# A recommender forward pass: three fields' embedding rows fetched by single DMAs from SyncE and ScalarE, high parts made by VectorE, the last chunks reordered

### What does this kernel compute?

```python
lin = bias + x_num @ w_num + lin_cat[fid, x_cat].sum(axis=1)
vn = x_num[:, :, None] * v_num[None, :, :]
vc = v_cat[fid, x_cat]
v = jnp.concatenate([vn, vc], axis=1)
sum_v = v.sum(axis=1)
interactions = 0.5 * (sum_v * sum_v - (v * v).sum(axis=1)).sum(axis=1, keepdims=True)
deep_in = jnp.concatenate([x_num, vc.reshape(vc.shape[0], -1)], axis=1)
h = jax.nn.relu(deep_in @ W1 + b1)      # 1677 -> 1024
h = jax.nn.relu(h @ W2 + b2)            # -> 512
h = jax.nn.relu(h @ W3 + b3)            # -> 256
deep_out = h @ Wo + bo
return lin + interactions + deep_out
```

### What does the change do?

Two more fields, 23 of tile 2 and 22 of tile 3, leave GpSimd's gathers, so that three are fetched row by row: SyncE issues 288 of the 384 rows (from the start on, after a few loads), ScalarE the other 96, in bursts of four between its other work in tiles 1 to 3. Rows are addressed by a byte offset into a separate copy of each field's table. The weights from item 4 on, the numeric inputs and the constants are issued by ScalarE. From tile 1's chunk 4 on VectorE makes the high part itself, except for tile 3's last two chunks. VectorE's interaction sums come in three pieces. In tile 3 the second-last chunk's products all stand ahead of the last chunk's transpose, and two bias products move ahead of the last chunk's products.

```diff
+LATE = [(2, 2 * LATE_CHUNK + 1), (3, 2 * LATE_CHUNK + 1), (3, 2 * LATE_CHUNK)]
+SP_ROWS = 2 * P + STACK
+ACT_BURST = 4
+ACT_CHUNKS = CHUNKS + 4
...
+        def late_numbers(eng, n0, count):
+            numbers = [eng.alloc_register(f"late{n}") for n in range(n0, n0 + count)]
+            eng.load(numbers, late_cols[0:1, n0:n0 + count])
+            return numbers
+        def late_row(eng, n, number):
+            i, p = n // P, n % P
+            tile, field = LATE[i]
+            a = field % 2
+            where = bass.ds(eng.snap(number, donate=True), ROW_BYTES)
+            to = g[p:p + 1, CHUNKS + LATE_TILES.index(tile), a * ROW:(a + 1) * ROW]
+            eng.dma_start(to.bitcast(U8), late_bytes[field][:, where]).then_inc(late_in[i], 16)
+            eng.free_register(number)
...
-            for i in range(8, ITEMS):
-                weight(i)
-            sp.wait_ge(late_ready, LATE)
-            late_rows(0, LATE * P)
+            sp.wait_ge(late_ready, 1)
+            for n0 in range(0, SP_ROWS, STACK):
+                for k, number in enumerate(late_numbers(sp, n0, STACK)):
+                    late_row(sp, n0 + k, number)
...
+            def weight(i):
+                act.wait_ge(lo_made, 2 * (i - RING + 1))
+                act.dma_start(raw[:, i % RING, :], weights[i]).then_inc(raw_in[i % RING], 16)
...
             for c in range(CHUNKS):
                 x_high(0, c)
+                weight(c + RING)
                 if c + 2 <= W1_ITEMS + 1:
                     high_part(c + 2)
...
+                for j in range(1, GROUPS - 2):
+                    rows_by_act()
+                    squares(t, j)
+                    rows_by_act()
...
             def x_low(t, c):
                 n = t * CHUNKS + c
-                dve.wait_ge(xhi_done, n + 1)
+                if not high_by_act(t, c):
+                    dve.wait_ge(l1_done, n - SLOTS + 1)
+                    dve.wait_ge(xt_done, n + 1)
+                    dve.tensor_copy(x_hi[:, n % SLOTS, :], xt(n)).then_inc(xhi_dve, 1)
+                x_high_made(dve, t, c)
...
                 for c in range(8, CHUNKS - 1):
-                    step(t, c)
+                    if t < LAST or c < CHUNKS - 2:
+                        step(t, c)
+                if t == LAST:
+                    layer1_a(t, CHUNKS - 2)
+                    layer1_b(t, CHUNKS - 2)
+                    turn_rows(t, CHUNKS - 1)
+                    pe.wait_ge(relu2, LAST)
+                    for acc, at in parts:
+                        pe.matmul(acc, pick, num_r[:, at:at + QUARTER], start=True, stop=False)
                 layer1_last(t)
```

More of the change, by code:

```diff
@@ L10 @@
 I32 = mybir.dt.int32
+U8 = mybir.dt.uint8
 ALU = mybir.AluOpType
@@ L17 @@
 ROW = K + 1
+ROW_BYTES = 4 * ROW
 BATCH = 512
@@ L43, with deepfm_kernel @@
 SLOTS = 3
-LATE = 1
 LATE_CHUNK = CHUNKS - 2
-LATE0 = 2 * LATE_CHUNK + 2 - LATE
+LATE = [(2, 2 * LATE_CHUNK + 1), (3, 2 * LATE_CHUNK + 1), (3, 2 * LATE_CHUNK)]
+LATE_TILES = [2, 3]
+SP_ROWS = 2 * P + STACK
+ACT_BURST = 4
+ACT_CHUNKS = CHUNKS + 4
+LATE_FIELDS = [2 * LATE_CHUNK, 2 * LATE_CHUNK + 1]
 def chunks_of(j):
     return 2 * j, min(2 * j + 2, CHUNKS)
-def deepfm_kernel(nc, x_cat, late_cat, table, numeric, row_consts, weights, out):
+def deepfm_kernel(nc, x_cat, late_cat, table, late_tables, numeric, row_consts, weights, out):
     with ExitStack() as ctx:
@@ L66, in deepfm_kernel @@
         cat = sb("cat", [P, TILES, FIELDS], I32)
-        wrap = sb("wrap", [P, TILES * FIELDS])
         field_base = sb("field_base", [P, TILES, FIELDS], I32)
         rows = sb("rows", [P, TILES, FIELDS], I32)
-        g = sb("g", [P, CHUNKS + 1, 2 * ROW])
-        late_row = sb("late_row", [1, LATE * P], I32)
+        g = sb("g", [P, CHUNKS + len(LATE_TILES), 2 * ROW])
+        late_cols = sb("late_cols", [1, len(LATE) * P], I32)
         ident = sb("ident", [P, P])
         ident_r = sb("ident_r", [P, P], F32R)
-        raw = sb("raw", [P, RING, H1])
         w_hi = sb("w_hi", [P, ITEMS, H1], F32R)
         w_lo = sb("w_lo", [P, ITEMS, H1], F32R)
+        raw = sb("raw", [P, RING, H1])
+        out_rows = raw[0:LAST, 0, 0:P]
+        out_last = raw[0:1, 0, P:2 * P]
         num_r = sb("num_r", [P, NCOLS], F32R)
@@ L89, in deepfm_kernel @@
         junk_h3 = sb("junk_h3", [P, H3], BF16)
-        junk_fm = sb("junk_fm", [P, K], BF16)
+        junk_fm = junk_h3[:, 0:K]
         field_sum = sb("field_sum", [P, 2, GROUPS, ROW])
@@ L109, in deepfm_kernel @@
         x_sq = hidden[0:STACK, NX0:NX0 + BATCH]
-        late_wrap = num_terms[:, :, :].rearrange("p t v -> p (t v)")[0:1, 0:LATE * P]
-        out_rows = raw[0:LAST, 0, 0:P]
-        out_last = raw[0:1, 0, P:2 * P]
+        sums_flat = field_sum[:, :, :, :].rearrange("p t j v -> p (t j v)")
+        late_wrap = sums_flat[0:1, 0:len(LATE) * P]
+        wrap = sums_flat[:, GROUPS * ROW:GROUPS * ROW + TILES * FIELDS]
         acc1 = [ps(f"acc1_{i}", [P, HALF]) for i in range(2)]
@@ L128, in deepfm_kernel @@
         late_ready = sem("late_ready")
-        late_in = sem("late_in")
+        late_in = [sem(f"late_in{i}") for i in range(len(LATE))]
         late_pool_in = sem("late_pool_in")
@@ L132, in deepfm_kernel @@
         consts_in = sem("consts_in")
-        raw_in = [sem(f"raw_in{s}") for s in range(RING)]
+        raw_in = [sem(f"raw_in{i}") for i in range(RING)]
         rows_in = [sem(f"rows_in{c}") for c in range(CHUNKS)]
@@ L151, in deepfm_kernel @@
         xt_done = sem("xt_done")
-        xhi_done = sem("xhi_done")
+        xhi_act = sem("xhi_act")
+        xhi_dve = sem("xhi_dve")
         xlo_done = sem("xlo_done")
@@ L191, in is_late @@
         def is_late(t, c):
-            return t == LAST and c == LATE_CHUNK
+            return t in LATE_TILES and c == LATE_CHUNK
         def slot_of(t, c):
-            return CHUNKS if is_late(t, c) else c
+            return CHUNKS + LATE_TILES.index(t) if is_late(t, c) else c
         def slots_of(t, j):
@@ L205, in linear, with high_by_act, n_of, x_high_made @@
             return g[:, slots_of(t, j), 0:2 * ROW:2 * ROW - 1]
+        def high_by_act(t, c):
+            return n_of(t, c) < ACT_CHUNKS or (t == LAST and c >= CHUNKS - 2)
+        def n_of(t, c):
+            return t * CHUNKS + c
+        def x_high_made(eng, t, c):
+            n = n_of(t, c)
+            if n < ACT_CHUNKS:
+                eng.wait_ge(xhi_act, n + 1)
+            elif high_by_act(t, c):
+                eng.wait_ge(xhi_act, ACT_CHUNKS + c - (CHUNKS - 2) + 1)
+            else:
+                eng.wait_ge(xhi_dve, n - ACT_CHUNKS + 1)
         def chunk_landed(eng, t, c):
             if is_late(t, c):
-                eng.wait_ge(late_in, 16 * LATE * P)
-                if LATE == 1:
+                for i, (tile, _) in enumerate(LATE):
+                    if tile == t:
+                        eng.wait_ge(late_in[i], 16 * P)
+                if t == 2:
                     eng.wait_ge(late_pool_in, 16)
@@ L213, in chunk_landed @@
                 eng.wait_ge(rows_in[c], 32 * (t + 1))
+        def late_numbers(eng, n0, count):
[10 more added lines that the diff above has]
+            eng.free_register(number)
+        late_bytes = {f: late_tables[f].rearrange("v k -> (v k)").bitcast(U8).rearrange("(a b) -> a b", a=1)
+                      for f in LATE_FIELDS}
         @block.sync
@@ L217, in _ @@
             by_tile = x_cat.rearrange("(t p) f -> p t f", p=P)
[L219 to L230, removed]
@@ L232, in _ @@
             sp.dma_start(cat[:, 0, :], x_cat[0:P, :]).then_inc(cat_in[0], 16)
-            weight(0)
-            weight(1)
-            weight(2)
+            sp.dma_start(late_cols[:, :], late_cat).then_inc(late_cat_in, 16)
+            sp.dma_start(raw[:, 0, :], weights[0]).then_inc(raw_in[0], 16)
+            sp.dma_start(raw[:, 1, :], weights[1]).then_inc(raw_in[1], 16)
+            sp.dma_start(raw[:, 2, :], weights[2]).then_inc(raw_in[2], 16)
             sp.dma_start(cat[:, 1:TILES, :], by_tile[:, 1:TILES, :]).then_inc(cat_in[1], 16)
-            sp.dma_start(late_row[:, :], late_cat).then_inc(late_cat_in, 16)
@@ L238, in _ @@
[L238 to L255, removed]
@@ L257, in _ @@
-            for i in range(8, ITEMS):
-                weight(i)
-            sp.wait_ge(late_ready, LATE)
-            late_rows(0, LATE * P)
+            sp.dma_start(raw[:, 3, :], weights[3]).then_inc(raw_in[3], 16)
+            sp.wait_ge(late_ready, 1)
+            for n0 in range(0, SP_ROWS, STACK):
+                for k, number in enumerate(late_numbers(sp, n0, STACK)):
+                    late_row(sp, n0 + k, number)
             by_rows = out.rearrange("(t b) o -> t (b o)", b=P)
@@ L288, in _ @@
                             pool.wait_ge(summed, 2 * ((t - 1) * GROUPS + c // 2 + 1))
-                    for a in range(2 - LATE if late else 2):
+                    for a in range(2):
+                        if late and (t, 2 * c + a) in LATE:
+                            continue
```

(107 more changed lines are left out.)

### What did one profiled run look like?

One profiled execution on the slowest core, in us unless ns is written; L12 is line 12 of the kernel. 1 busy time (PEld: TensorE's weight loads), 2 busy tenths in 40 slices (PEclk: granted clock), 3 DMA queues, 4 the chain that ended last, 5 costly groups with the idle time before them and its releaser, 6 DMA issues.

```text
span 149.5 us, 2446 instructions
## 1 busy us (share of the span) xinstructions
PE 132.3 (88%) x647; PEld 103.2 (69%) x647; DVE 77.8 (52%) x221; ACT 60.5 (40%) x162; POOL 98.2 (66%) x110
## 2 busy tenths in 40 slices
PE   0329579998989999999999999997999999889994
PEld 0127356766767788787777788765778887668982
DVE  2515967999687892074375042433470424334723
ACT  4516356897569650222360142223610513125130
POOL 3777777777777777777777777777777777720000
PEclk9999999999999999999999999999999999999999
DMA  4986999899796343242243333332243332320000
GB/s 124 351 271 97 194 207 301 257 218 288 212 281 183 27 30 31 27 28 29 30 27 31 27 27 29 28 29 27 28 30 31 26 27 27 27 21 4 0 0 0
DMA packets 6951, 13.57 MB, mean 91 GB/s; under 512 B 2805, under 2 KB 2938, under 8 KB 6938
## 3 DMA queue, kind: packets, MB, share of 16 engines
q0 software_dynamic: 3296, 3.43, 25.1%
q1 hardware_dynamic: 3642, 9.98, 21.9%
HBM read 13.41 MB, written 0.00 MB: 90 GB/s over the span
## 4 chain that ended last, share of the span: by engine, by line
PE 44%; POOL 22%; DMA 14%; issue 10%; DVE 7%; ACT 1%; POOLq 1%
POOL g L290 22%; DMA g<-in_table,rows 9%; PE acc L727 6%; PE acc L730 6%; PE acc L720 6%; DMA raw<-in_weights 4%; DVE w_lo L468 4%; PE acc L793 3%; PE acc L790 3%; PE acc L789 3%; PE xt_ps L698 2%; PE ht_ps L780 1%; PE acc L811 1%; DMA cat<-in_x_cat 1%; DVE num_r L474 1%
## 5 line engine op out<-in xcount | busy, mean ns | idle before, releaser
L290 POOL DMA_INDIRECT g<-in_table,rows x103 | 97.4, 945 | 32.9 <-issue 28.7
L496 DVE TENSOR_TENSOR x_lo<-xt_ps,x_hi 128x128 fp32r<-128x128 f32 x52 | 15.0, 289 | 46.7 <-ACT x_hi L311 46.3
L311 ACT ACTIVATE x_hi<-xt_ps 128x128 fp32r<-128x128 f32 x52 | 14.3, 275 | 54.3 <-PE xt_ps L698 54.0
L727 PE MATMUL acc<-w_lo,x_hi 128*128 128x512 f32 x90 | 32.6, 443 | 0.0
L720 PE MATMUL acc<-w_hi,x_hi 128*128 128x512 f32 x90 | 29.1, 404 | 0.0
L730 PE MATMUL acc<-w_hi,x_lo 128*128 128x512 f32 x90 | 28.6, 400 | 0.0
L698 PE MATMUL xt_ps<-ident,g 128*128 128x128 f32 x52 | 14.7, 283 | 8.6 <-DMA g<-in_table,rows 8.4
L299 ACT ACTIVATE w_hi<-raw 128x1024 fp32r<-128x1024 f32 x18 | 19.0, 1057 | 6.7 <-DMA raw<-in_weights 6.6
L730 PEld LDWEIGHTS acc<-w_hi,x_lo 128*128 128x128 f32 x90 | 17.1, 191 | 4.2 <-DVE x_lo L496 0.2
L468 DVE TENSOR_TENSOR w_lo<-raw,ht_ps 128x512 fp32r<-128x512 f32 x25 | 16.5, 683 | 6.6 <-PE ht_ps L690 5.4
L720 PEld LDWEIGHTS acc<-w_hi,x_hi 128*128 128x128 f32 x90 | 16.6, 191 | 3.7 <-ACT x_hi L311 0.6
(11 more groups left out here) (130 smaller groups left out, 169.8 us busy)
## 6 DMA issues: line engine op xcount, KB each, us to landing
raw<-in_weights SPq DMA_DIRECT2D x18, 512.0 KB, 4.9
g<-in_table SPq DMA_DIRECT2D x128, 0.3 KB
g<-in_table,rows POOLq DMA_INDIRECT x103, 3.4
hidden<-in_numeric SPq DMA_DIRECT2D x2, 108.1 KB, 6.1
consts<-in_row_consts SPq DMA_DIRECT2D x1, 129.0 KB, 6.8
hidden<-in_numeric SPq DMA_DIRECT2D x1, 100.1 KB, 7.5
cat<-in_x_cat SPq DMA_DIRECT2D x1, 39.0 KB, 5.7
cat<-in_x_cat SPq DMA_DIRECT2D x1, 13.0 KB, 1.7
```

What stands on the lines that cost most here:

```text
L290: pool.indirect_dma_start(g[:, slot_of(t, c), a * ROW:(a + 1) * ROW], None, table, bass.IndirectOffsetOnAxis(rows[:, t, 2 * c + a:2 * c + ...
L311: act.activation(x_hi[:, n % SLOTS, :], xt(n), ACT.Copy).then_inc(xhi_done, 1)
L496: dve.tensor_tensor(x_lo[:, n % SLOTS, :], xt(n), x_hi[:, n % SLOTS, :].bitcast(F32), ALU.subtract).then_inc(xlo_done, 1)
L727: pe.matmul(acc[:, :], x_hi[:, n % SLOTS, :], w_lo[:, c, w], start=False, stop=False)
```

### How long did it take before?

| what | value |
| --- | --- |
| time, median of 3 runs | 151.34 us (151.31 to 151.76) |
| the profiled execution: its time, its span | 151.31 us, 149.5 us |
| busy: PE, DVE, ACT, POOL | 132.3, 77.8, 60.5, 98.2 us |
| granted TensorE clock, whole span | 1.00 |
| ScalarE's high part of one weight item (x18) | 1.06 us |
| ScalarE's high part, VectorE's low part of one input chunk (x52 each) | 0.28 and 0.29 us |
| the instruction alone of one of SyncE's row DMAs (x128) | 0.225 us |

### Faster or slower?

Slower: a run takes 7.7% more time than it did.

The changed kernel takes 163.46 us (median of 10 runs, 162.27 to 165.84) against 151.57 us before (151.31 to 151.76, 10 runs): ratio 1.0774, 95% interval 1.0735 to 1.0814. The profiled execution took 161.34 us, its span is 159.5 us, against 149.5 us before.

The account below looks back on a forecast made before the run. GpSimd's gathers set the pace from about 96 us to the last rows; with rows early, TensorE itself is the limit. Sum: 151.3 - 1.7 - 0.4 + 0.7 = 149.9 us, range 148.5 to 152.6 us.

Parts of the forecast that it names:

- ScalarE's share of the rows: Single rows issued by ScalarE in tiles 1 to 3: the prediction's sum had no term for them.
- SyncE's 288 rows: At 0.476 us each they take 137 us, delaying tile 3's chunk 11: about 164 us; held unlikely, slower overall 0.25.
- Two gathers off GpSimd: One gather fewer in tile 2 and one in tile 3: last rows land about 2.5 us earlier.
- The rest of the sum: Whole kernel: 1.7 and 0.4 us won, 0.7 us lost to a later start, giving 149.9 us.
- waits for gathered rows: TensorE's four idle places, 2.51 us in all: 1.7 us won, tile 3's chunk 10 keeping 0.57 us.
- The delay by the weights on ScalarE: Weight issues at 0.35 us each on ScalarE start tile 1 0.5 to 1 us later, passed on by TensorE.
- The 0.4 us from the last two chunks: End of tile 3: about 0.4 us won, as pending products no longer stand behind the last transpose.
- VectorE's high parts: VectorE's copies cost about 0.29 us a chunk, which its idle time should hold; ScalarE's handover goes.

### Why was the prediction wrong?

The main cause of the 12 us loss is the 96 row DMAs that ScalarE issues in 24 bursts of four: with those bursts taken off ScalarE, fixed rows brought by one DMA of SyncE in their place and all else of the change kept, the kernel took 150.29 us instead of 163.46 us, 1.2 us under the kernel before (151.50 us in those runs). ScalarE's work and the rows themselves waited behind the bursts, and TensorE waited for both.

- **The step that failed: ScalarE's share of the rows had no price.** The prediction put ScalarE down for the weight transfers, at 0.35 us each, and for a start of tile 1 that is 0.5 to 1 us later; its sum has no term for the 96 rows. It knew a pace for single rows (SyncE's 0.476 us before the change) and did not apply it to ScalarE. At that pace the 32 rows that ScalarE puts out in tile 3, behind the second layer's high part, are some 15 us, and four squares of 0.42 us stand between them; in the kernel before, TensorE's transposes of chunks 4 and 11 of tile 3, about the same stretch, stood 13.8 us apart. Measured, that stretch of ScalarE took 16.9 us (122.27 to 139.13 us), while TensorE went from chunk 4's transpose at 121.95 us to the point where it wanted chunk 11 at 135.19 us, 13.2 us.
- **Where the loss came out.** Twice ScalarE reached the first layer's ReLU late, and TensorE waited 2.58 us each time; the last rows came late, and TensorE waited 5.02 us. Behind that wait TensorE was also slower, which the prediction had no term for either: the transpose of the second-last chunk and the products behind it, up to the last chunk's products, took 145.57 - 140.21 = 5.36 us instead of the 138.69 - 135.55 = 3.14 us that they took with tile 3's bursts taken off: pairs of products stood 0.85 us apart instead of 0.47 us, at a granted clock of 0.50 (half of full speed). Sum: 2.58 + 2.58 + 5.02 + 2.22 = 12.4 us; the profile without bursts had its tile 2 start 1.15 us later (76.43 against 75.28 us), which leaves 11.25 us, and the two spans differ by 159.5 - 148.3 = 11.2 us. With tile 3's bursts alone taken off the kernel took 155.14 us, with those of tiles 1 and 2 alone taken off 156.88 us, so each part of the cause costs time by itself. The prices are rough: by these medians 8.3 and 6.6 us, together more than the 13.2 us that all bursts cost; by the spans of the profiled executions (152.6 and 155.6 us) 6.9 and 3.9 us of 11.2 us.
- **SyncE's 288 rows, named as the strongest way to slower at 164 us, were not it.** That the total came out near that figure is chance: the mechanism was another. SyncE's pace fell to 0.392 us a row, under the 0.43 us that the prediction had judged enough, and its last row went out at 119.5 us, before chunk 11 of tile 3 was wanted at 135 us. The rows that came late were ScalarE's; with SyncE's 288 rows kept and ScalarE's 96 gone the kernel took 150.29 us.
- **Two gathers off GpSimd free 2.5 us at the end: right.** Its last gather started 2.53 us earlier (128.43 against 130.96 us), and the 2.51 us that TensorE had waited for gathered rows in tiles 2 and 3 were gone.
- **The rest of the sum: right in total, by misses that cancel.** 149.9 us was predicted; the change without ScalarE's bursts took 150.29 us, and with field 22 of tile 3 back on GpSimd and no rows on ScalarE 150.49 us. Of the waits for gathered rows, put at 1.7 us won with 0.57 us left at chunk 10 of tile 3, none is recorded any more in tiles 2 and 3 without the bursts. The delay by the weights on ScalarE, put at 0.5 to 1 us, came out between 0.2 and 1.6 us (tile 2's first transpose at 75.28 to 76.67 us in the five profiles with it, 75.10 us before); no run put the weights back alone, so that they are its cause is not shown. In the profile without bursts the delay was 1.33 us, and the 2.51 us won less this delay are 1.18 us, about what its span is shorter by (148.3 against 149.5 us). The later start itself also gave the rows more time. The 0.4 us from the last two chunks did not show: from the second-last chunk's transpose to the last chunk's products it is 134.42 - 131.27 = 3.15 us without bursts and was 135.49 - 132.23 = 3.26 us before, with 0.53 us of waiting in it. The new order has two bias products within that stretch, so the two are not like for like.
- **VectorE's high parts** took 0.289 us each (33 of them), and no wait of TensorE for them is recorded from tile 2 on.

On DMA issue divided over engines, the Trainium skill's page "Trainium Kernel Development and Optimization", under "Key Constraints", says that issuing from several engines concurrently "only saves the sequencer's issue time". The traces show a saving, 1.24 us of GpSimd's time for each field taken off it, and the other side: the issue time is spent on the engine that takes the rows over, about 0.48 us of ScalarE's for each (3.82 us of its time for eight).

What stays open: the profiled execution of the changed kernel, 161.34 us, is the fastest measured; where the slower ones, up to 165.84 us, lost the rest was not traced.

### What carries over to other kernels?

An engine's low busy share is no proof of room for DMA issue. ScalarE was busy 34% of the changed kernel's span, and another 41.7 us of the 159.5 us, shown as idle, went into issuing, in order with its work. Before giving small DMAs to a compute engine, multiply rows by the pace of a row, and compare the bursts between two of its duties with the time that the critical engine needs between the same two. Ask also what the moved work can still win: here a field fewer on GpSimd in tile 3 had next to nothing left to gain. With that field gathered by GpSimd again, and no rows on ScalarE, TensorE waited 0.2 us for rows and the kernel took 150.49 us, against 150.29 us with the field left to one DMA.

### What did the runs show of the hardware?

Issue time on ScalarE appears in the profile as idle time with the releaser "issue". This row of the changed kernel's waits (us in total, times, longest us) has 14 of them:

```profile
ACT junk_sq L352 <- issue: 41.7, 14, 4.0
```

The row DMAs themselves and the loads of their row numbers into registers (instructions on line L257 and L247 of the changed kernel; duration min/median/max in ns):

```profile
L257 SPq DMA_DIRECT2D g<-in_late_table x288: 227/228/328, 6.5 to 119.1; - x144
L257 ACTq DMA_DIRECT2D g<-in_late_table x96: 234/235/541, 64.9 to 138.9; - x96
```

```profile
L247 ACTq TENSOR_LOAD <-late_cols x24: 479/486/777, 64.4 to 137.1; - x24
L247 SPq TENSOR_LOAD <-late_cols x9: 2060/2122/2180, 4.4 to 106.4; - x9
```

A row's DMA instruction takes about the same time on the two engines, 0.228 and 0.235 us; a burst of four adds a load of 0.49 us, 0.12 us a row, where SyncE's 32 numbers share one of 2.12 us, 0.07 us a row. Against the kernel before, which addressed rows by their number in one table, SyncE's pace fell from 0.476 to 0.392 us a row with byte offsets into separate tables. The DMA instruction itself took no less (0.225 us before), and no run changed the addressing alone, so what saved the time is not shown.

A wait can cost more than its length. Windows of the changed kernel (busy us and instructions of PE, PEld, DVE, ACT and POOL, then the granted clock, the DMA share and GB/s):

```profile
130.00:140.00 10.00, 5.18 (x24) 3.52 (x22) 2.58 (x10) 1.02 (x4) 0.00 (x0) 0.94 0.05 4
140.00:145.00 5.00, 4.79 (x13) 3.75 (x14) 0.88 (x3) 0.68 (x3) 0.00 (x0) 0.50 0.00 0
145.00:160.00 15.00, 12.41 (x86) 10.22 (x85) 6.32 (x22) 3.81 (x12) 0.00 (x0) 0.96 0.01 2
```

After the 5.02 us without work TensorE ran at the lower of its two levels, 1.2 GHz, in the five microseconds that follow (0.50), which cost 2.22 us. It fell behind the wait of 4.70 us too, when only tile 3's bursts were left: 0.59 from 136.6 to 141.6 us, and 141.63 - 136.60 = 5.03 us for the stretch that took 3.14 us without the wait. The stretch from 75 to 95 us, with a wait of 2.58 us in it, shows 1.00. The Trainium skill's page "TensorE: Matmul & The Clock Gate", Part 1, has half rate as the state after idling. The trace agrees with 0.50.
